# Six decoder and query weight loads, four loads of the first x, and the expert result stored ahead of the next loads

## The chip, the cores and the metric

The kernel runs on one core of a Trainium2 chip. The metric is the device time in microseconds of one execution. The engines meant below are TensorE (PE; its weight loads are PEld), VectorE (DVE), ScalarE (ACT), GpSimd (POOL) and SyncE (SP), which here issues nearly all the transfers. They run side by side and order themselves by semaphores only.

## The reference

Two branches read the layer norm of the same x (2 x 4096 tokens, 512 wide), and both are added to x:

```python
xn = _layernorm(x)                                   # x: (2, 4096, 512)

# attention branch: linear attention with relu features, 32 heads of 16
q, k, v = relu(xn @ qkv_weight.T)
vk   = einsum('bnhe,bnhd->bhed', [v, 1], k)
y    = (vk q)[:D] / ((vk q)[D:] + 1e-15)
attn = y @ proj_weight.T + proj_bias

# feed-forward branch with a mixture of 8 experts, 2 per token
spikes = sigmoid(xn @ enc_w + enc_b)                 # 512 -> 1024
cont   = spikes @ s2c_w + s2c_b                      # 1024 -> 64
comb   = top-2 weights of softmax(relu(cont @ r_w1 + r_b1) @ r_w2 + r_b2)
eo     = relu(cont @ e_w1[e] + e_b1[e]) @ e_w2[e] + e_b2[e]    # 64 -> 512 -> 64
rates  = sigmoid(sum(comb * eo) @ c2s_w + c2s_b)     # 64 -> 1024
dec    = sigmoid(rates @ dec_w + dec_b)              # 1024 -> 512
ffn    = layernorm(dec) * ln_g + ln_b

return x + attn + ffn
```

## The kernel before

Four stages follow one another, with a barrier of all engines between them: `front` (layer norm, encoder, router), `keyvalue` (keys, values and their products; the tokens are scattered by expert into a table of slots in HBM), `experts`, and `decode` (decoder, queries, output). The change lies in `experts`, with one waited number in `decode`.

Matrices are kept as a pair of a rounded value and the rest, so a product is done as two or three matmuls. A weight that is loaded in full (`dec_raw`, `wq_raw`, `c2s_raw`) has to be split first: ScalarE copies a chunk of it into the `_h` tile, then VectorE subtracts that from the raw chunk into the `_l` tile. For `dec` there are 8 chunks and for `wq` 4, each 128 x 512.

**The expert stage.** NS = 39 tiles of 512 slots, each of one expert. An index n counts quarters: tile g = n // 4, quarter j = n % 4. In each quarter PE does `second(n - 3)` (C_O, expert output, two matmuls), `first(n)` (C_H, hidden layer, two matmuls), at j = 0 `turn_in(g + 1)` (four transposes of gathered slots, C_T) and at j = 1 `turn_out(g - 2)` (four transposes of a result, C_Y). ScalarE writes `ch` from C_T, `hidh` from C_H in each quarter and `eo` from C_O at j = 2 (`close`). VectorE writes `cl`, `hidl` in each quarter and at j = 1 the reduction into `yo` (`close_tile(g - 2)`). Each engine's program is one fixed order, so an operation that waits holds everything behind it on its engine. In the first tiles come the last matrix products of the second sequence too (`matrix(n)`).

**Transfers of a tile.** SP issues them in one order, and each waits there for its buffer: `next_expert(g)` (two loads into one of four `wt` buffers, L854 and L856; it waits for the last C_O and the `eo` of tile g - 4), `next_slots(g + 1)` (into one of three `gt` buffers, L847), then the extra loads of some tiles, then `store(g - 6)` (`yo`, one of three buffers, to `eo_scratch`, L1102; it waits for the reduction). `close_tile(g)` on VectorE waits until the store of tile g - 3, which last used the same `yo` buffer, has landed (`eo_stored`).

**Extra loads.** At g = 2: all of `dec_raw` (2 MB), `wq_raw` (1 MB), `bias2` (0.5 MB) and `ln_g` (0.25 MB). At g = 8: `c2s_raw` (0.5 MB) and block 0 of the saved normalised x, `xsd` (2 MB), which `decode` reads first. GpSimd adds the two rows of `bias2` once they are in. The twelve splits are done at the end of tiles 2 to 13, that of `c2s` at the end of tile 16.

Of the kernel before, what the change touches and what calls it, by code (L numbers as in the profile page):

```python
# [19 lines left out]
KC = DIM // P  # L20
# [1051 lines left out]
def experts(nc, d, T, S):  # L1072
    with ExitStack() as ctx:  # L1073
# [9 lines left out]
        DEC = [("dec", c) for c in range(HC)] + [("wq", c) for c in range(KC)]  # L1083

        block = ctx.enter_context(nc.Block())

        @block.sync
        def _(sp):
            def next_slots(g):
                if g >= 3:  # L1090
                    sp.wait_ge(S["tin_done"], g - 2)
                load_slots(sp, d, T, S, g)
# [7 lines left out]
            def store(g):  # L1100
                sp.wait_ge(S["yo_out"], g + 1)
                sp.dma_start(d["eo"][g * BLK:(g + 1) * BLK, :].rearrange("(p j) c -> p j c", j=NT), yo[g % 3][:, :, :])\  # L1102
                    .then_inc(S[f"eo_stored{g % 3}"], 16)

            next_slots(1)
            for g in range(1, NS):
                next_expert(g)
                if g + 1 < NS:
                    next_slots(g + 1)
                if g == 2:  # L1110
                    sp.dma_start(T["dec_raw"][:, :, :], d["dec_w"][:, :].rearrange("p (c n) -> p c n", n=DIM))\
                        .then_inc(S["w_in1"], 16)
                    sp.dma_start(T["wq_raw"][:, :, :], d["wqp"][0].rearrange("p (c n) -> p c n", c=KC))\
                        .then_inc(S["w_in2"], 16)
                    sp.dma_start(T["bias2"][:, :, :], d["bias2"][:, :, :]).then_inc(S["vec_in"], 16)
                    sp.dma_start(T["ln_g"][:, :], d["ln_g"][:, :]).then_inc(S["vec_in"], 16)
                if g == 8:
                    sp.wait_ge(S["ks_out"], BATCH)
                    sp.wait_ge(S["m_done"], BATCH * KC)
                    sp.dma_start(T["c2s_raw"][:, :], d["c2s_w"][:, :]).then_inc(S["w_in3"], 16)  # L1120
                    sp.dma_start(f32(T["xsd"][:, :, :, :]), d["xs"][0]).then_inc(S["xsd_in"], 16)
                if g >= 6:
                    store(g - 6)
            for g in range(NS - 6, NS):
                store(g)
# [9 lines left out]
        def _(act):  # L1135
# [22 lines left out]
            for n in range(LAST + LAG):  # L1158
# [9 lines left out]
                matrix(n)  # L1168
                if j == 3 and 2 <= g < 2 + len(DEC):
                    name, c = DEC[g - 2]  # L1170
                    act.wait_ge(S["w_in1" if name == "dec" else "w_in2"], 32)
                    act.activation(T[name + "_h"][:, c, :], T[name + "_raw"][:, c, :], ACT.Copy).then_inc(S["wh_out"], 1)
                if j == 3 and g == 16:
                    act.wait_ge(S["w_in3"], 32)
                    act.activation(T["c2s"][:, :], T["c2s_raw"][:, :], ACT.Copy).then_inc(S["wh_out"], 1)
# [79 lines left out]
        def _(dve):  # L1255
# [22 lines left out]
            for n in range(LAST + LAG):  # L1278
# [10 lines left out]
                if j == 1 and g >= 2:  # L1289
                    close_tile(g - 2)  # L1290
                if j == 3 and 2 <= g < 2 + len(DEC):
                    name, c = DEC[g - 2]
                    dve.wait_ge(S["wh_out"], W_DEC + g - 1)
                    dve.tensor_tensor(T[name + "_l"][:, c, :], T[name + "_raw"][:, c, :], f32(T[name + "_h"][:, c, :]),
                                      ALU.subtract).then_inc(S["wl_out"], 1)
                if j == 3 and g == 16:
                    dve.wait_ge(S["wh_out"], W_C2S + 1)
                    dve.tensor_tensor(T["c2s"][MOE:P, :], T["c2s_raw"][MOE:P, :], f32(T["c2s"][MOE:P, :]), ALU.subtract)\
                        .then_inc(S["wl_out"], 1)
# [6 lines left out]
def decode(nc, d, T, S, out_dram):  # L1306
    with ExitStack() as ctx:
# [156 lines left out]
        def _(pe):  # L1464
            def query(i, t):
                n = i * NT + t
                if t == 0:
                    pe.wait_ge(S["xsd_in"], 16 * i + 16)
                if t >= 2:
# [345 lines left out]
```

## Time and profile before

| | us |
|---|---|
| Median of 3 runs | 1924.97 |
| Lowest and highest | 1924.58, 1926.62 |
| The profiled execution, its own time | 1925.53 |
| Its span, first to last instruction | 1923.8 |
| PE busy | 1875.3 (97%) |
| DVE busy | 1074.4 (56%) |
| ACT busy | 748.5 (39%) |
| POOL busy | 381.5 (20%) |
| Mean granted TensorE clock | 0.993 |

The sizes of the transfers of a tile, by the page: 513 and 160 KB of weights, 256 KB of slots, 128 KB stored. How to read the profile: a number L1285 is a line of the kernel; a name such as `C_O<-hidh,wt` gives what an instruction writes and reads. "Idle before" is the time for which the engine stood before an instruction, with what released it. A matmul's record lasts longer than its share of the engine, since matmuls overlap: at full clock one of 512 columns starts some 0.23 us after another and is shown with 0.39. PEclk is the granted TensorE clock as a share of 2.4 GHz; 0.5 is the lower level, 1.2 GHz.

### The profile page before, as it was taken

To read this page: it belongs to the slowest core of one execution; us is meant where nothing else is said; L and a number is where in the kernel's file an instruction comes from. 1 tells how busy PE (TensorE), PEld (TensorE's weight loads), DVE (VectorE), ACT (ScalarE), POOL (GpSimd) and SP (SyncE) were. 2 spreads that over 40 slices of the span, in tenths; PEclk is the share of its full clock that TensorE was granted. 3 is DMA by queue.
4 is the path that set the end of the run, shared out by engine and by line. 5 is a ranking of instruction groups with operands and counts; after the bars stand their busy time and mean duration, and the time that the engine had idled before them with its cause. 6 is when DMAs were issued, how large, how long until landed. Compare 5 with 4: busy or idle time off the path is not lost. (4 is left out here: it accounts for less than half of the span.)

```text
span 1923.8 us, 24719 instructions
## 1 busy us (share of the span) xinstructions
PE 1875.3 (97%) x8924; PEld 1555.4 (81%) x8924; DVE 1074.4 (56%) x1999; ACT 748.5 (39%) x1265; POOL 381.5 (20%) x422
## 2 busy tenths in 40 slices
PE   7999999999999999999899989999999999999997
PEld 5888888888788888887688778888888888888886
DVE  6555556553542222222798755666666666666666
ACT  4545555555121222112687613333333333333333
POOL 1000000000004444430000032222222222222221
PEclk9999999999999999999999999999999999999999
DMA  5561333432123223331977522222222222222211
GB/s 211 215 260 67 148 131 116 181 144 91 68 88 115 94 103 117 117 129 37 329 227 236 182 101 72 94 93 93 94 84 83 85 88 94 85 91 94 94 50 66
DMA packets 74824, 233.92 MB, mean 122 GB/s; under 512 B 9856, under 2 KB 15952, under 8 KB 68176
## 3 DMA queue, kind: packets, MB, share of 16 engines
q1 hardware_dynamic: 66432, 219.58, 31.5%
q0 software_dynamic: 8272, 12.76, 2.1%
q8 instruction: 72, 1.18, 0.2%
q14 instruction: 48, 0.39, 0.1%
HBM read 151.95 MB, written 80.36 MB: 121 GB/s over the span
## 5 line engine op out<-in xcount | busy, mean ns | idle before, releaser
L106 PE MATMUL AB_E<-xs,enc_h 128*128 128x512 f32 x512 | 207.3, 405 | 0.0
L108 PE MATMUL AB_E<-xs,enc_h 128*128 128x512 f32 x512 | 200.8, 392 | 0.0
L107 PE MATMUL AB_E<-xs,enc_l 128*128 128x512 f32 x512 | 200.4, 391 | 0.0
L1535 PE MATMUL D_D<-dec_h,rateh 128*128 128x512 f32 x512 | 200.1, 391 | 0.0
L1536 PE MATMUL D_D<-dec_l,rateh 128*128 128x512 f32 x512 | 199.8, 390 | 0.0
L1537 PE MATMUL D_D<-dec_h,ratel 128*128 128x512 f32 x512 | 199.3, 389 | 0.0
L1376 POOL DMA_INDIRECT ga<-eo_scratch,idx x64 | 65.9, 1030 | 656.1 <-DVE ratel L1641 472.4
L581 DVE TENSOR_TENSOR spl<-sp_t,sph 128x512 fp32r<-128x512 f32 x128 | 88.6, 692 | 185.3 <-ACT sph L400 185.2
L900 POOL DMA_INDIRECT slots_scratch<-ctok,idx x128 | 123.4, 964 | 240.2 <-DVE v L1031 120.7
L396 ACT ACTIVATE sp_t<-AB_E,cols 128x512 f32<-128x512 f32 x128 | 88.2, 689 | 193.4 <-PE AB_E L108 193.4
L1413 ACT ACTIVATE q<-D_X 128x512 f32<-128x512 f32 x64 | 38.2, 598 | 256.0 <-PE D_X L1477 256.0
L1431 ACT ACTIVATE rate<-D_Y,cols 128x512 f32<-128x512 f32 x128 | 87.9, 687 | 121.6 <-PE D_Y L1516 121.6
L1641 DVE TENSOR_TENSOR ratel<-rate,rateh 128x512 fp32r<-128x512 f32 x128 | 88.0, 688 | 63.6 <-ACT rateh L1439 63.6
L1604 DVE SCALAR_TENSOR_TENSOR qk<-D_X,ks 128x512 f32<-128x512 f32 x64 | 44.3, 691 | 140.5 <-ACT q L1413 140.5
L106 PEld LDWEIGHTS AB_E<-xs,enc_h 128*128 128x128 f32 x512 | 96.8, 189 | 21.1 <-DVE xs L569 3.3
L108 PEld LDWEIGHTS AB_E<-xs,enc_h 128*128 128x128 f32 x512 | 96.6, 189 | 21.2
L1535 PEld LDWEIGHTS D_D<-dec_h,rateh 128*128 128x128 f32 x512 | 96.1, 188 | 20.9
L1537 PEld LDWEIGHTS D_D<-dec_h,ratel 128*128 128x128 f32 x512 | 96.1, 188 | 20.9
L1536 PEld LDWEIGHTS D_D<-dec_l,rateh 128*128 128x128 f32 x512 | 96.1, 188 | 20.5
L107 PEld LDWEIGHTS AB_E<-xs,enc_l 128*128 128x128 f32 x512 | 97.0, 189 | 17.7
L1285 DVE SCALAR_TENSOR_TENSOR hidl<-C_H,hidh 128x512 fp32r<-128x512 f32 x156 | 103.5, 682 | 7.1 <-ACT hidh L1167 2.8
L1475 PE MATMUL D_X<-wq_h,xsd 128*128 128x512 f32 x256 | 100.3, 392 | 3.0 <-PEq L1073 3.0
(297 smaller groups left out, 4509.8 us busy)
## 6 DMA issues: line engine op xcount, KB each, us to landing
xs_scratch<-xs SPq DMA_DIRECT2D x16, 2048.0 KB, 8.6
xsd<-xs_scratch SPq DMA_DIRECT2D x16, 2048.0 KB, 7.9
xs<-xs_scratch SPq DMA_DIRECT2D x14, 2048.0 KB, 8.2
wt<-ew_scratch SPq DMA_DIRECT2D x39, 513.0 KB, 3.7
x<-in_x SPq DMA_DIRECT2D x16, 1024.0 KB, 5.7
xd<-in_x SPq DMA_DIRECT2D x16, 1024.0 KB, 5.8
out_y<-out SPq DMA_DIRECT2D x64, 256.0 KB, 2.0
slots_scratch<-zt SPq DMA_DIRECT2D x1, 9984.0 KB
```

The source lines that it names most:

```text
L106: pe.matmul(out, w_hi, x_hi, start=start, stop=False)
L107: pe.matmul(out, w_lo, x_hi, start=False, stop=False)
L108: return pe.matmul(out, w_hi, x_lo, start=False, stop=stop)
L396: act.activation(T["sp_t"][:, m % 2, :], bE[m % 2][:, :], ACT.Tanh, bias=T["enc_b"][:, m:m + 1], scale=0.5).then_inc(S["sp_out"], 1)
L581: dve.tensor_tensor(T["spl"][:, n % 3, :], T["sp_t"][:, m % 2, :], f32(T["sph"][:, n % 3, :]), ALU.subtract)\
L900: pool.indirect_dma_start(d["slots"][:, :], bass.IndirectOffsetOnAxis(ap=T["idx2" if second else "idx1"][:, t:t + 1], axis=0), T["ctok"][: ...
L1285: dve.scalar_tensor_tensor(out=hidl[:, n % 4, :], in0=bH[n % 4][:, :], scalar=0.0, in1=f32(hidh[:, n % 4, :]), op0=ALU.max, op1=ALU.subtract)\
L1475: pe.matmul(bX[t % 2][:, :], xs[:, 0, c, o], T["wq_h"][:, c, :], start=(c == 0), stop=False)
L1535: pe.matmul(bD[t][:, :], rateh[:, n % 3, o], T["dec_h"][:, k, :], start=(k == 0), stop=False)
L1536: pe.matmul(bD[t][:, :], rateh[:, n % 3, o], T["dec_l"][:, k, :], start=False, stop=False)
L1537: m = pe.matmul(bD[t][:, :], ratel[:, n % 3, o], T["dec_h"][:, k, :], start=False, stop=(k == HC - 1))
L1641: dve.tensor_tensor(ratel[:, n % 3, :], rate[:, k % 2, :], f32(rateh[:, n % 3, :]), ALU.subtract)\
```

## The change

Four things are done.

- `store` moves ahead of `next_expert` and works on tile g - 5 in place of g - 6; five stores are left for the end in place of six.
- The decoder and query weights are loaded as six parts of two chunks (0.5 MB) at g = 5, 8, 11, 14, 17 and 20, in turns on two semaphores; from the third part on, SP waits first until the splits of the part before the last are done. The splits are in tiles 5, 6, 8, 9, and so on to 20, 21.
- `c2s_raw` is loaded at g = 22 and split in tile 26. `xsd` comes as four parts of 0.5 MB at g = 23, 25, 27 and 29, and the first query of `decode` waits for all four.
- `bias2` and `ln_g` are loaded at g = 31.

What is computed stays the same.

```diff
--- before.py
+++ after.py
@@ -1082,6 +1082,10 @@
         M_AT, KS_AT, m_bank = (4, 5, 6, 7), 8, (bO[1], bY, bT, bY)
         DEC = [("dec", c) for c in range(HC)] + [("wq", c) for c in range(KC)]
 
+        W_PART, C2S_TILE, XS_PART, VEC_TILE = (5, 8, 11, 14, 17, 20), 22, (23, 25, 27, 29), 31
+        SPLIT = {W_PART[k // 2] + k % 2: k for k in range(len(DEC))}
+        C2S_SPLIT = 26
+
         block = ctx.enter_context(nc.Block())
 
         @block.sync
@@ -1102,26 +1106,35 @@
                 sp.dma_start(d["eo"][g * BLK:(g + 1) * BLK, :].rearrange("(p j) c -> p j c", j=NT), yo[g % 3][:, :, :])\
                     .then_inc(S[f"eo_stored{g % 3}"], 16)
 
+            def weight_part(k):
+
+                if k >= 2:
+                    sp.wait_ge(S["wh_out"], W_DEC + 2 * k - 2)
+                name, c = DEC[2 * k]
+                src = d["dec_w"][:, :].rearrange("p (c n) -> p c n", n=DIM) if name == "dec" else \
+                    d["wqp"][0].rearrange("p (c n) -> p c n", c=KC)
+                sp.dma_start(T[name + "_raw"][:, c:c + 2, :], src[:, c:c + 2, :]).then_inc(S[f"w_in{1 + k % 2}"], 16)
+
             next_slots(1)
             for g in range(1, NS):
+                if g >= 5:
+                    store(g - 5)
                 next_expert(g)
                 if g + 1 < NS:
                     next_slots(g + 1)
-                if g == 2:
-                    sp.dma_start(T["dec_raw"][:, :, :], d["dec_w"][:, :].rearrange("p (c n) -> p c n", n=DIM))\
-                        .then_inc(S["w_in1"], 16)
-                    sp.dma_start(T["wq_raw"][:, :, :], d["wqp"][0].rearrange("p (c n) -> p c n", c=KC))\
-                        .then_inc(S["w_in2"], 16)
-                    sp.dma_start(T["bias2"][:, :, :], d["bias2"][:, :, :]).then_inc(S["vec_in"], 16)
-                    sp.dma_start(T["ln_g"][:, :], d["ln_g"][:, :]).then_inc(S["vec_in"], 16)
-                if g == 8:
+                if g in W_PART:
+                    weight_part(W_PART.index(g))
+                if g == C2S_TILE:
                     sp.wait_ge(S["ks_out"], BATCH)
                     sp.wait_ge(S["m_done"], BATCH * KC)
                     sp.dma_start(T["c2s_raw"][:, :], d["c2s_w"][:, :]).then_inc(S["w_in3"], 16)
-                    sp.dma_start(f32(T["xsd"][:, :, :, :]), d["xs"][0]).then_inc(S["xsd_in"], 16)
-                if g >= 6:
-                    store(g - 6)
-            for g in range(NS - 6, NS):
+                if g in XS_PART:
+                    c = XS_PART.index(g)
+                    sp.dma_start(f32(T["xsd"][:, :, c, :]), d["xs"][0][:, :, c, :]).then_inc(S["xsd_in"], 16)
+                if g == VEC_TILE:
+                    sp.dma_start(T["bias2"][:, :, :], d["bias2"][:, :, :]).then_inc(S["vec_in"], 16)
+                    sp.dma_start(T["ln_g"][:, :], d["ln_g"][:, :]).then_inc(S["vec_in"], 16)
+            for g in range(NS - 5, NS):
                 store(g)
             for k in range(3):
                 sp.wait_ge(S[f"eo_stored{k}"], 16 * NS // 3)
@@ -1166,11 +1179,12 @@
                     wait(act, S["e2_done"], n - 3)
                     act.activation(hidh[:, n % 4, :], bH[n % 4][:, :], ACT.Relu).then_inc(S["hidh_out"], 1)
                 matrix(n)
-                if j == 3 and 2 <= g < 2 + len(DEC):
-                    name, c = DEC[g - 2]
-                    act.wait_ge(S["w_in1" if name == "dec" else "w_in2"], 32)
+                if j == 3 and g in SPLIT:
+                    k = SPLIT[g]
+                    name, c = DEC[k]
+                    act.wait_ge(S[f"w_in{1 + k // 2 % 2}"], 32 + 16 * (k // 4))
                     act.activation(T[name + "_h"][:, c, :], T[name + "_raw"][:, c, :], ACT.Copy).then_inc(S["wh_out"], 1)
-                if j == 3 and g == 16:
+                if j == 3 and g == C2S_SPLIT:
                     act.wait_ge(S["w_in3"], 32)
                     act.activation(T["c2s"][:, :], T["c2s_raw"][:, :], ACT.Copy).then_inc(S["wh_out"], 1)
 
@@ -1288,12 +1302,13 @@
                 matrix(n)
                 if j == 1 and g >= 2:
                     close_tile(g - 2)
-                if j == 3 and 2 <= g < 2 + len(DEC):
-                    name, c = DEC[g - 2]
-                    dve.wait_ge(S["wh_out"], W_DEC + g - 1)
+                if j == 3 and g in SPLIT:
+                    k = SPLIT[g]
+                    name, c = DEC[k]
+                    dve.wait_ge(S["wh_out"], W_DEC + k + 1)
                     dve.tensor_tensor(T[name + "_l"][:, c, :], T[name + "_raw"][:, c, :], f32(T[name + "_h"][:, c, :]),
                                       ALU.subtract).then_inc(S["wl_out"], 1)
-                if j == 3 and g == 16:
+                if j == 3 and g == C2S_SPLIT:
                     dve.wait_ge(S["wh_out"], W_C2S + 1)
                     dve.tensor_tensor(T["c2s"][MOE:P, :], T["c2s_raw"][MOE:P, :], f32(T["c2s"][MOE:P, :]), ALU.subtract)\
                         .then_inc(S["wl_out"], 1)
@@ -1465,7 +1480,7 @@
             def query(i, t):
                 n = i * NT + t
                 if t == 0:
-                    pe.wait_ge(S["xsd_in"], 16 * i + 16)
+                    pe.wait_ge(S["xsd_in"], 16 * KC + 16 * i)
                 if t >= 2:
                     pe.wait_ge(S["prod_out"], n - 1)
                 else:
```

## Rows read from the trace of the kernel before

**Rows 1.** The page: span, and busy time of each engine.

```profile
span 1923.8 us, 24719 instructions
PE 1875.3 (97%) x8924; PEld 1555.4 (81%) x8924; DVE 1074.4 (56%) x1999; ACT 748.5 (39%) x1265; POOL 381.5 (20%) x422
```

**Rows 2.** Stretches: PE, PEld, DVE, ACT, POOL busy us (instructions), PEclk, DMA share, GB/s.

```profile
923.69:930.68 6.99, 5.19 (x27) 3.50 (x25) 4.55 (x7) 4.36 (x8) 1.29 (x1) 1.00 1.03 393
...
935.31:939.89 4.58, 4.58 (x25) 3.75 (x24) 4.38 (x8) 3.85 (x8) 0.00 (x0) 1.00 0.77 240
...
949.06:953.65 4.59, 4.59 (x25) 3.74 (x24) 3.08 (x5) 3.88 (x8) 0.00 (x0) 1.00 1.05 411
953.65:963.77 10.12, 6.40 (x25) 5.06 (x24) 5.73 (x10) 3.96 (x8) 0.00 (x0) 0.83 0.82 284
...
1000.39:1005.82 5.43, 4.88 (x25) 3.71 (x24) 5.00 (x8) 4.07 (x7) 0.00 (x0) 1.00 0.78 228
...
1010.42:1014.98 4.56, 4.56 (x26) 3.74 (x24) 3.77 (x7) 3.35 (x6) 0.00 (x0) 1.00 0.73 237
```

**Rows 3.** Waits of the expert stage: total us, times, longest us.

```profile
PE C_O L1235 <- DVE hidl L1285: 4.4, 3, 3.7
DVE yo L1273 <- DMA eo_scratch<-yo: 4.4, 1, 4.4
...
PE C_H L1224 <- DMA wt<-ew_scratch: 0.7, 1, 0.7
```

**Rows 4.** Timeline at both stops of PE: start us, us, instruction [idle before].

```profile
928.58 0.39 PE L1236 MATMUL C_O<-hidl,wt 128*128 128x512 f32 x1
...
929.71 0.50 PE L1224 MATMUL C_H<-ch,wt 128*128 128x512 f32 x1 [0.74 <-DMA wt<-ew_scratch]
...
930.68 0.55 PE L1199 MATMUL C_T<-ident,gt 128*128 128x128 f32 x3 [0.24 <-DMA gt<-slots_scratch]
...
953.65 0.60 PE L1199 MATMUL C_T<-ident,gt 128*128 128x128 f32 x4
...
956.63 0.69 DVE L1273 TENSOR_REDUCE yo<-C_Y 128x256 f32<-128x512 f32 x1 [4.42 <-DMA eo_scratch<-yo]
...
957.97 0.79 PE L1235 MATMUL C_O<-hidh,wt 128*128 128x512 f32 x1 [3.72 <-DVE hidl L1285]
```

**Rows 5.** SP's issues around 945 and 1000 us, from its timeline.

```profile
944.38 1.34 SPq L856 DMA_DIRECT2D wt<-ew_scratch  x1
...
946.71 0.43 SPq L1121 DMA_DIRECT2D xsd<-xs_scratch  x1
947.18 0.43 SPq L1102 DMA_DIRECT2D eo_scratch<-yo  x1
...
999.77 0.35 SPq L854 DMA_DIRECT2D wt<-ew_scratch  x1
...
1000.69 0.42 SPq L847 DMA_DIRECT2D gt<-slots_scratch  x1
1001.16 0.43 SPq L1102 DMA_DIRECT2D eo_scratch<-yo  x1
```

**Rows 6.** Landings: store at 947.2; then stores and slots, 1000 to 1090; weights, 914:923.

```profile
DMA to landing us min/median/max: 9.3/9.3/9.3
...
DMA to landing us min/median/max: 3.4/4.0/5.1
...
DMA to landing us min/median/max: 3.9/4.2/5.2
...
DMA to landing us min/median/max: 9.5/11.8/13.8
```

**Rows 7.** ACT's eo and DVE's reduction in the tile that begins at 995.83.

```profile
998.30 0.69 ACT L1154 ACTIVATE eo<-C_O,wt 128x512 f32<-128x512 f32 x1 [0.27 <-PE C_O L1236]
...
998.90 0.67 DVE L1273 TENSOR_REDUCE yo<-C_Y 128x256 f32<-128x512 f32 x1
```

**Rows 8.** POOL's only instruction in the expert stage, from the timeline.

```profile
926.85 1.29 POOL L1132 TENSOR_TENSOR bias<-bias 128x512 f32<-128x512 f32 x1 [71.08 <-DMA ln_g<-in_ln_g]
```

## The prediction

> **What bounds the kernel now.** I read the page first: PE is busy for 97% of the span [rows 1], so time can only be won where PE stands idle or runs slowly. The change touches the expert stage alone, so the next view is PE cut there into stretches, from one block of transposes of gathered slots (C_T, one per tile of 512 slots) to the next [rows 2]. An undisturbed tile takes 4.58 us with PE busy throughout. Three stretches stand out: tile 2 (6.99 us), tile 8 (10.12 us) and tile 17 (5.43 us). Tiles 0 and 1 also hold the start and the second sequence's matrix work, which the change leaves alone.
>
> The waits and the timeline name the causes. In tile 8, PE waits 3.72 us for hidl, which VectorE makes late because its reduction into yo stood 4.4 us waiting for a store of eo to land [rows 3, 4]. PE then restarts slowly: the clock over the stretch is 0.83 on average against 1.00 in its neighbour, which is a part of the stretch at the lower of the two levels (1.2 GHz), and it fell right after PE had been idle [rows 2, 4]. In tiles 2 and 3, PE waits 0.74 us for expert weights and 0.24 us for slots [rows 3, 4]. Both are DMA lateness, and SP's list says why. The store was issued at 947.18, right behind a 2 MB load of xsd at 946.71, and took 9.3 us to land, where 4.0 us is the median later in the stage [rows 5, 6]. The weights that tile 3 wants were issued at 915 us, behind 3.75 MB of decoder and query weights and vectors, and the worst of that group landed after 13.8 us [rows 6].
>
> **The change part by part.**
>
> *The store ahead of the next loads.* Before, the result of tile m is stored when SP has issued the loads for tile m+6; after, ahead of those for tile m+5. How much room does that give? In an undisturbed tile (16) that begins at 995.83 us, the loads go out at 999.77 and the store of tile 13 at 1001.16, 5.3 us after the start of the tile [rows 5]. That buffer is wanted two tiles later, at the place where tile 16 has its reduction, 3.1 us in [rows 7]: 2 x 4.58 + 3.1 - 5.3 = 7.0 us from issue to need. Store 2 had less: one weight issue took 1.34 us instead of the usual 0.35, the c2s and xsd issues stood before it, and it went out 5.0 us before VectorE wanted it (at about 952.2; the row's start less its wait) [rows 4, 5]. After the change a store goes out as soon as its reduction has ended, 3.7 us into tile m+2 [rows 7], and is wanted 3.1 us into tile m+5: 3 x 4.58 - 0.6 = 13.1 us. Even the 9.3 us of the delayed store would fit. So tile 8 should come down to 4.58: a gain of 10.12 - 4.58 = 5.54 us [rows 2], of which 3.7 is the wait and the rest the slow restart. What is late next in tile 8? PE's next operands (weights, slots) cause no wait there now even under the burst, and their burst goes too.
>
> *What the store's wait delays.* SP now waits for the reduction before it may issue the loads; queued behind it are the two weight loads, the slots and any part. Before, SP was released by eo, which ended at 998.99, and issued at 999.77, 0.78 later [rows 5, 7]. After, the reduction ends at 999.57, the store takes about 0.45 and the same 0.78 follows: about 1000.8, so the loads are 1.0 us later. The tightest are the slots: now 1000.69, then 1001.7, 5.9 us into the tile, wanted three tiles later: 13.7 - 5.9 = 7.8 us. They land in 4.2 us, at worst 5.2 in the quiet part [rows 6]. This leaves 2.6 us, so I cost the delay at nothing. If that cover were gone, the wait of tiles 2 and 3 is the nearest price.
>
> *Weights in six parts.* Removed at tile 2: 3 MB of loads and 0.75 MB of vectors. The two waits of tiles 2 and 3 then go. PE's starts give their worth: one C_H follows another after 0.23 us at full pace, and after the C_O at 928.58 the next C_H should start at 928.81 and, two products on, C_T at 929.27. It started at 930.68 [rows 4]. The gain is 1.41 us. The operands behind are ready (hidl and ch of that tile were done before), so nothing else should be late by much. I take 1.41, bounds 0 and 1.41. The matrix work that also lengthens tile 2 is untouched and stays.
>
> The twelve splits on ScalarE and VectorE keep their number and size, and only their tiles change (two, then one without). The tile at 935.31, with a split, takes 4.58 and the one at 1010.42, without, takes 4.56 [rows 2], so moving them is worth zero. The c2s split moves from tile 16 to tile 26. It is followed by the long stretch of tile 17, 5.43 us, which is 0.86 over a plain tile; the same loss should appear after tile 26. Net zero; bounds -0.86 and +0.86.
>
> *What the parts do to the queue.* An undisturbed tile moves 240 GB/s x 4.58 us = 1.10 MB [rows 2]. A part adds 128 x 2 x 512 x 4 bytes = 0.52 MB, together 1.62 MB or 355 GB/s over the tile, and the vectors add 0.79 MB, 412 GB/s. The stretch before the stall moved 411 GB/s [rows 2]. A part therefore delays what is behind it by at most 0.52 MB / 411 GB/s = 1.3 us (1.9 for the vectors) and the backlog is gone within the tile or the next one. The slots would land in at most 5.2 + 1.3 = 6.5 us (7.1), against 7.8. Cost zero, upper bound one miss of 1.41 us in each of 12 places. A last guard: the wait before part k asks for splits that were done two tiles earlier, so it holds up nothing. Seven more issues on SP at some 0.45 us each lie in SP's idle time.
>
> Here a rule of the Trainium skill speaks against the change. "DMA: Bandwidth & Descriptors" (section Anatomy of one DMA) fits a transfer as 2.0 us plus bytes over 436 GB/s, and the same page asks for transfers of at least 1 MiB. By that fit, as an estimate, ten parts of 0.5 MiB instead of 2, 1 and 2 MiB take 32 us instead of 18, 14 us more, and if all of that stood on the path the kernel would end near 1932 us. The trace shows transfers overlapping in the queue, not adding up: the stretch of 411 GB/s holds expert weights of a quarter of that size, and smaller stores, beside xsd [rows 2].
>
> *POOL's bias sum* (one operation of 1.29 us [rows 8]) moves to about tile 28. Nobody in the stage waits for it. If it kept VectorE out for its whole length, VectorE's free time per plain tile (4.56 - 3.77 = 0.8 us [rows 2]) would leave 0.5 us. I take zero, bound 0.5.
>
> *First x in four parts.* It is wanted only when the next stage starts, and the last part is issued in tile 26 of 39. Zero.
>
> **The sum.** 5.54 + 1.41 = 6.95 us off. The profiled execution took 1925.53 us, of which the span is 1923.8; it is 0.56 us above the median 1924.97 of the timed runs. 1925.53 - 6.95 = 1918.58 for a profiled execution, and 1918.0 for the median.
>
> **The rivals.** *Only the large stall goes.* Behind the weights of tile 3 another operand is late, or the gain there is given back: 1924.97 - 5.54 = 1919.4. Against it: the rows show everything else ready. *Some parts miss.* One to three of the twelve loads behind a part come late at 1.41 us each: 1919.4 to 1922.2. For it: SP's issues are sometimes 1 us longer than usual [rows 5], and the margin behind the vectors is only 0.7. *The stall moves.* The change doesn't do what it says: PE's stop in tile 8 has another cause, or the wait for a store returns at the x parts. Then 1.4 us or nothing is won: 1923.6 to 1925.0. Against it: 9.3 us from 947.18 ends at 956.5, and VectorE's reduction starts at 956.63 [rows 4, 5]. *Slower: the queue fills up.* If the queue can't carry much over the 240 GB/s of a plain tile, the load behind each of the 12 places is late (six weight parts, c2s, four x parts, the vectors): 12 x 1.41 = 16.9 us, 1934.9 in place of 1918.0. It decides once slots take over 7.8 us to land, and the kernel is slower by over 0.2% from eight such places on. The skill's 1 MiB rule stands beside this rival. Against it: 393 and 411 GB/s in two stretches [rows 2].
>
> **How the numbers follow.** Forecast 1918.0 with chance 0.70 (1917 to 1919); only the large stall 0.10; some misses 0.08; the stall moves 0.08; slower 0.04. About 0.2%, 3.85 us, is what a measurement of this kernel can tell from no change. Faster by more (under 1921.1) takes the first two and most of the third: 0.84. Within: 0.11. Slower: 0.05. For the range, the low end is the forecast less the 0.86 of tile 17, should it vanish, and less a run's scatter of some 0.7: 1916.4. The high end takes in two misses and a little scatter: 1921.2. What is left out is the stall that moves and the slower case.
>
> **What would show it.** The stretch of tile 8 at 4.6 us with a clock of 1.00 and no wait of the yo reduction for a store shows the first term; no PE wait for wt or gt in tile 3, and a stretch of about 5.6 us for tile 2, the second. One stretch of about 5.4 us should stand after tile 26. Loads issued 1 us later within a tile show the cost that I hid, and slots landing in under 7.8 us that the cover holds. I am wrong if a stretch with a part is longer than 4.6 us, or if PE stops anywhere between tiles 19 and 30 other than behind the c2s split.

## The result, and the profile after

| | before | after |
|---|---|---|
| Median of the runs of this comparison (6 each), us | 1926.99 | 1918.55 |
| Lowest and highest, us | 1924.58, 1930.12 | 1916.57, 1920.02 |
| The profiled execution, its own time, us | 1925.53 | 1919.66 |
| Its span, us | 1923.8 | 1917.9 |
| Mean granted TensorE clock | 0.993 | 0.992 |

The ratio of the times is 0.9957, with a 95% interval of 0.9947 to 0.9967: faster by 0.43%, of a kernel whose runs scatter by some 3 us to either side. The forecast was 1918.0, in a range of 1916.4 to 1921.2. (Three more runs of the kernel before on the chip of this comparison raised its median from the 1924.97 that the prediction started from.)

The first lines of the page of the kernel after. PE is busy 1.9 us less than in [rows 1] and the span is 5.9 us shorter, so 4 us of idle time have gone.

```profile
span 1917.9 us, 24726 instructions
PE 1873.4 (98%) x8924; PEld 1554.3 (81%) x8924; DVE 1074.9 (56%) x1999; ACT 748.8 (39%) x1265; POOL 382.4 (20%) x422
```

The stretches from one C_T to the next, columns as in [rows 2]: tiles 2, 3, 8, 24 and 27.

```profile
924.23:929.82 5.59, 4.76 (x27) 3.72 (x26) 3.35 (x6) 3.84 (x7) 0.00 (x0) 1.00 0.34 105
929.82:934.40 4.58, 4.58 (x25) 3.75 (x24) 3.80 (x7) 3.35 (x6) 0.00 (x0) 1.00 0.79 255
...
952.67:957.24 4.57, 4.57 (x26) 3.75 (x25) 3.81 (x7) 3.47 (x7) 0.00 (x0) 1.00 0.83 265
...
1025.74:1030.30 4.56, 4.56 (x25) 3.75 (x24) 3.80 (x7) 3.35 (x6) 0.00 (x0) 1.00 1.00 337
1039.44:1044.85 5.41, 4.86 (x25) 3.71 (x24) 5.00 (x8) 4.07 (x7) 0.00 (x0) 1.00 0.92 308
```

Tile 8 takes 4.57 us where it took 10.12, tile 2 takes 5.59 where it took 6.99 [rows 2]. The long stretch that stood after the c2s split in tile 17 now stands in tile 27, with 5.41 us for 5.43. Tile 24 holds an x part and 337 GB/s and is not longer for it. All other tiles from 3 on lie between 4.56 and 4.59 us.

All that PE waits for in the expert stage after (total us, times, longest). Neither of the DMA waits of [rows 3] is left, and VectorE's wait for a store is gone too. PEq stands for the barrier at the start of the stage.

```profile
PE C_T L1213 <- PEq L861: 1.6, 1, 1.6
PE C_H L1238 <- issue: 1.5, 1, 1.5
PE C_Y L1223 <- ACT ks L729: 0.8, 1, 0.8
PE C_Y L1223 <- ACT eo L1167: 0.8, 1, 0.8
PE C_O L1249 <- DVE hidl L1299: 0.6, 1, 0.6
PE C_Y L723 <- DVE ml L751: 0.5, 1, 0.5
```

SP's issues in tile 4, which begins at 934.40 us, and then how long the slots took to land from 925 us to the end of the stage:

```profile
938.17 0.33 SPq L1106 DMA_DIRECT2D eo_scratch<-yo  x1
939.33 0.35 SPq L854 DMA_DIRECT2D wt<-ew_scratch  x1
...
940.24 0.42 SPq L847 DMA_DIRECT2D gt<-slots_scratch  x1
...
DMA to landing us min/median/max: 3.9/5.0/6.6
```

The store goes out 3.8 us into the tile, the weights 4.93 and the slots 5.84: the delay of 1.0 us against [rows 5] that the prediction put down to the new place of the store. The slots land after 6.6 us at the most, against the 7.8 us of room that the prediction worked out, and the stores after 6.3 us at the most.

**Where 5.9 us come from.** C_T to C_T, the two traces differ in tile 8 by 5.55 us, in tile 2 by 1.40, and in all others from tile 3 to the end of the stage by 0.26 together. That is 7.2 us. Another 0.33 us was won ahead of the stage, where nothing was changed. And 1.64 us were lost in places that the change doesn't touch: 0.87 in the first two stretches of the stage and 0.77 after the start of the next. The clock shows what happened there. After:

```profile
907.49:910.92 3.43, 1.98 (x6) 1.32 (x7) 1.74 (x3) 0.60 (x1) 0.00 (x0) 0.52 0.52 128
910.92:916.92 6.00, 6.00 (x24) 5.00 (x23) 4.10 (x7) 3.37 (x6) 0.00 (x0) 0.71 1.02 362
...
1100.53:1110.00 9.47, 8.92 (x30) 6.95 (x31) 3.25 (x7) 1.36 (x3) 4.50 (x5) 0.73 0.78 265
```

and before:

```profile
907.82:910.67 2.85, 1.40 (x7) 0.87 (x8) 1.52 (x3) 0.60 (x1) 0.00 (x0) 0.91 0.53 124
910.67:916.38 5.71, 5.71 (x24) 4.68 (x23) 4.22 (x7) 3.34 (x6) 0.00 (x0) 0.75 1.01 363
...
1107.20:1116.70 9.50, 8.96 (x33) 7.01 (x34) 3.99 (x8) 1.79 (x3) 4.97 (x6) 0.82 0.76 262
```

Both stages start behind a barrier at which PE is idle (1.6 and 3.0 us), and the granted clock then falls to its lower level (1.2 GHz) for a while. In this execution after, it stayed there longer: 0.52 and 0.71 in the first two stretches against 0.91 and 0.75, and 0.73 against 0.82 after the second barrier. (The last rows of both cover about the same time, so there the loss shows in the work and not in the length: the 13th product of the stage starts 5.16 us after the first one, where it was 4.41 before.) In another profiled execution of the same kernel (the second set below), the same first stretches took 3.07 and 5.71 us, the 13th product behind the second barrier started after 4.40 us, and the span was 1915.2 at a mean clock of 0.995. So this is scatter between executions and no effect of the change: 5.55 + 1.40 + 0.26 + 0.33 - 1.64 = 5.90.

### The profile page after: what moved, and what is told of

It reads as the page before. It is cut to its first block and busy times, and to the rows that moved or that the text cites. A ratio compares the mean times of both kernels' runs of the same rounds, so it can differ in the third digit from the quotient of the medians.

```text
span 1917.9 us, 24726 instructions
## 1 busy us (share of the span) xinstructions
PE 1873.4 (98%) x8924; PEld 1554.3 (81%) x8924; DVE 1074.9 (56%) x1999; ACT 748.8 (39%) x1265; POOL 382.4 (20%) x422
```

## The experiments

In all of them the kernel before ran on the same chip, and each ratio is to it. Store only, loads only, weights only and a part in every tile share one set of runs of before (median 1926.47 us); the second set of after, c2s in halves and the two with the whole x share another (1926.34), and the other four a third (1926.42). An interval reaches some 2 to 3 us to either side, so medians that lie closer together than that are not told apart; such readings rest on the stretches. The stretches are those of one profiled execution each, C_T to C_T; what is not named was 4.5 to 4.65 us (tiles 0 and 1 aside, and tile 27 or 17 with its c2s split, 5.4).

| kernel | median us | ratio (95% interval) | stretches that stand out, us |
|---|---|---|---|
| before | 1926.99 | 1 | tile 2: 6.99; 8: 10.12 |
| after | 1918.55 | 0.9957 (0.9947 to 0.9967) | tile 2: 5.59 |
| after, second set | 1918.64 | 0.9962 (0.9949 to 0.9975) | 2: 5.58 |
| store only | 1922.73 | 0.9984 (0.9975 to 0.9993) | 2: 6.63; 8: 8.04; 9: 6.21 |
| loads only | 1917.22 | 0.9955 (0.9942 to 0.9969) | 2: 5.58 |
| weights only | 1927.24 | 1.0001 (0.9991 to 1.0010) | 2: 5.59; 8: 11.85; 31: 6.17 |
| a part in every tile | 1920.29 | 0.9969 (0.9959 to 0.9979) | 2: 5.60; 31: 5.96; 32 to 36: 4.7 each |
| c2s in halves | 1918.82 | 0.9958 (0.9946 to 0.9970) | 2: 5.59; 27: 4.62; 29: 4.67 |
| whole x at 23 | 1921.20 | 0.9972 (0.9962 to 0.9983) | 2: 5.59; 23: 7.94 |
| whole x at 23, old store | 1923.78 | 0.9986 (0.9977 to 0.9995) | 2: 5.59; 23: 10.35 |
| four parts together at 23 | 1922.70 | 0.9979 (0.9968 to 0.9991) | 2: 5.59; 23: 7.75 |
| x in halves | 1918.58 | 0.9962 (0.9948 to 0.9976) | 2: 5.59 |
| x in halves, old store | 1922.49 | 0.9979 (0.9970 to 0.9989) | 2: 5.59; 23: 5.52; 27: 8.24; 31: 5.10 |
| whole weights at 5 | 1923.45 | 0.9980 (0.9970 to 0.9990) | 2: 5.59; 5: 7.50 |

**My theory** after the result: both stops of PE come from bytes queued ahead of what it needs next. What counts for each transfer is the time from its issue to its need against the time that the bytes ahead of it take; how the loads are cut matters only through that. **The rivals**: the store's place alone made tile 8 long; the parts alone cure all and the store's place is of no account; the sort of transfer (one large one) and not the bytes is what delays; the gain is in the move away from tiles 2 and 8, whose surroundings are special.

### Each half of the change by itself

Store only, on the kernel before:

```diff
             for g in range(1, NS):
+                if g >= 5:
+                    store(g - 5)
                 next_expert(g)
...
-                if g >= 6:
-                    store(g - 6)
-            for g in range(NS - 6, NS):
+            for g in range(NS - 5, NS):
```

> Only the store moves ahead of the next loads; all extra loads stay whole and where they were. Theory A, the store's place is all that made tile 8 long: tile 8 falls from 10.1 to 4.6 us and nothing takes its place, 5.5 us less than before. Theory B, the burst of 2.5 MB (c2s and the first x) hits the next operands: the slots issued at 949.4 in the kernel before landed some 10 us later, at about 959.5, while an undelayed tile 9 would want them at 958.2 and the loads now go out 1.0 us later, so PE waits 1.3 to 2.3 us there, plus a slow restart of up to 1.6 us: 2 to 4 us less than before. Both: tile 2 stays at 7.0 us with its waits for weights and slots, as those come from the burst at tile 2.

Measured: 0.9984, some 3 us less than before (1.3 to 4.8 by the interval), where the whole change brings 8. Theory B. In the trace the reduction waits no more, but PE does, at the end of the stretch of tile 8: SP's issues first, then PE's instructions with their idle time before them, then the stretch of tile 9 (columns as in [rows 2]).

```profile
948.66 0.43 SPq L1123 DMA_DIRECT2D xsd<-xs_scratch  x1
...
950.96 0.49 SPq L856 DMA_DIRECT2D wt<-ew_scratch  x1
...
961.34 0.50 PE L1224 MATMUL C_H<-ch,wt 128*128 128x512 f32 x1 [2.41 <-DMA wt<-ew_scratch]
...
962.71 0.97 PE L1199 MATMUL C_T<-ident,gt 128*128 128x128 f32 x4 [0.64 <-DMA gt<-slots_scratch]
...
962.71:968.92 6.21, 6.21 (x24) 5.19 (x25) 3.33 (x6) 3.56 (x7) 0.00 (x0) 0.73 0.68 227
```

The weights issued 2.3 us behind the whole x took 10.3 us, and PE stood 2.41 us for them and 0.64 for the slots. The stretch of tile 8 is still 8.04 us, and that of tile 9, 6.21 with no wait in it: PE runs the start of it at the lower clock (0.73 on average). In the kernel before these took just as long (up to 10.2 us for weights issued at 948.95 and 10.1 for the slots) but could not be seen, since PE was stopped for the store meanwhile. Tile 2 stayed long, at 6.63. In this trace tiles 8 and 9 together take 14.25 us, where they took 14.68 before, so the store alone is worth 0.4 us there and 0.8 over the whole stage. The timed runs say more, and the trace, of the slowest of the eleven, does not show where the rest is.

Loads only, on the kernel after:

```diff
             for g in range(1, NS):
-                if g >= 5:
-                    store(g - 5)
                 next_expert(g)
...
+                if g >= 6:
+                    store(g - 6)
-            for g in range(NS - 5, NS):
+            for g in range(NS - 6, NS):
```

> The parts and their places as in the changed kernel, but the store behind the loads, for tile g - 6, as before. Theory A, splitting and spreading alone cure both stops: every stretch from tile 3 on is 4.57 us but for that behind the c2s split, and the time equals the changed kernel's (6 us less than before), with stores landing in at most 6.6 us against 7.0 of room. Theory B, the store's place matters too: behind a part a store lands more than 7.0 us after its issue, VectorE's reduction waits again, and one or more tiles get longer by 1 us or more; 3 us less than before, or nothing.

Measured: 0.9955, the same as the change within the intervals, and the same stretches. Theory A. The stores' landing from 925 us on, and VectorE's waits for a store:

```profile
DMA to landing us min/median/max: 1.7/5.3/6.7
...
DVE yo L1287 <- DMA eo_scratch<-yo: 0.8, 2, 0.5
```

The 7.0 us of room that the prediction worked out hold for a tile without an extra load. Where x or the vectors are issued first, the store leaves up to 1 us later: the store behind the vectors landed after 6.4 us and the reduction waited 0.48 us for it, so the room there was 6.0 us. Another reduction waited 0.27 us behind a part of x. Neither wait reached PE. So cutting and spreading the loads carry the whole gain that can be measured, and the store's new place adds only margin here.

Weights only, on the kernel with the loads only: the first x whole and beside c2s at tile 8 again.

```diff
-        W_PART, C2S_TILE, XS_PART, VEC_TILE = (5, 8, 11, 14, 17, 20), 22, (23, 25, 27, 29), 31
+        W_PART, C2S_TILE, XS_PART, VEC_TILE = (5, 8, 11, 14, 17, 20), 8, (23, 25, 27, 29), 31
...
                     sp.dma_start(T["c2s_raw"][:, :], d["c2s_w"][:, :]).then_inc(S["w_in3"], 16)
+                    sp.dma_start(f32(T["xsd"][:, :, :, :]), d["xs"][0]).then_inc(S["xsd_in"], 16)
-                if g in XS_PART:
-                    c = XS_PART.index(g)
-                    sp.dma_start(f32(T["xsd"][:, :, c, :]), d["xs"][0][:, :, c, :]).then_inc(S["xsd_in"], 16)
```

The first query waits for one load of x again.

> The decoder and query weights in six parts and the vectors late, but c2s and the whole first x (2.5 MB) still at tile 8 and the store as before. Theory A, the two stops are independent: only the second term of the sum, tile 2 at 5.6 in place of 7.0 us, 1.4 us less than before, and the long tile 8 stays at about 10.1 us. Theory B, they are linked (what piled up in the queue at tile 2 makes tile 8 late too): tile 8 is shorter by several us as well.

Measured: 1.0001, no gain at all. Tile 2 gave its 1.4 us, tile 8 took 1.7, and tile 31 another 1.6. SP's issues, VectorE's reduction and PE's restart of tile 8, and VectorE's reduction of tile 31:

```profile
945.08 0.43 SPq L1116 DMA_DIRECT2D dec_raw<-in_dec_w  x1
...
946.03 0.43 SPq L1129 DMA_DIRECT2D xsd<-xs_scratch  x1
946.51 0.67 SPq L1106 DMA_DIRECT2D eo_scratch<-yo  x1
...
957.14 0.69 DVE L1285 TENSOR_REDUCE yo<-C_Y 128x256 f32<-128x512 f32 x1 [6.14 <-DMA eo_scratch<-yo]
...
958.48 0.80 PE L1247 MATMUL C_O<-hidh,wt 128*128 128x512 f32 x1 [5.44 <-DVE hidl L1297]
...
1066.42 0.69 DVE L1285 TENSOR_REDUCE yo<-C_Y 128x256 f32<-128x512 f32 x1 [2.05 <-DMA eo_scratch<-yo]
```

I had overlooked that part 1 of the weights has its place at g = 8 as well: it queues up with c2s and x, 3.0 MB in place of 2.5, the store behind them waits longer, and VectorE's wait is 6.14 us in place of 4.42 [rows 4]. Tile 8 rises from 10.12 to 11.85. And behind the vectors a store in its old place came late by 2.05 us and made tile 31 long, where in the kernel with the loads only the reduction waited 0.48 us and no tile was longer: there the store took 6.4 us, here 8.0, with 6.0 of room in both. Why it took longer here the runs don't show. So the old place stands on the edge, and neither theory is right as it was put: the stops have one cause, bytes ahead, and add up where they meet.

### Size against place

The whole first x by itself at tile 23, store ahead:

```diff
-                if g in XS_PART:
-                    c = XS_PART.index(g)
-                    sp.dma_start(f32(T["xsd"][:, :, c, :]), d["xs"][0][:, :, c, :]).then_inc(S["xsd_in"], 16)
+                if g == 23:
+                    sp.dma_start(f32(T["xsd"][:, :, :, :]), d["xs"][0]).then_inc(S["xsd_in"], 16)
...
-                    pe.wait_ge(S["xsd_in"], 16 * KC + 16 * i)
+                    pe.wait_ge(S["xsd_in"], 16 * i + 16)
```

> The changed kernel with the first x as one load of 2 MB at tile 23 (issued in tile 20), the store ahead of the loads. Theory A, with the store ahead a whole x does no harm once it stands alone: the next weights are issued some 3.6 us behind it, it takes about 9.3 us to land, and they land 2 us later, after 7.6 us against 8.3 of room: tiles 20 to 25 stay at 4.57 us and the time is that of the changed kernel. Theory B, as where only the store was moved: weights and slots land after some 10 us, PE waits about 2 us in tile 22 or 23 and restarts slowly, 2 to 4 us more than the changed kernel.

Measured: 0.9972 against 0.9962, which the intervals don't tell apart; the trace does, with tile 23 at 7.94 us. Theory B, but without the slow restart; my sum for A was wrong. SP's issues, PE's wait, the landings of all the weights, and the stretch of tile 23:

```profile
1014.97 0.43 SPq L1132 DMA_DIRECT2D xsd<-xs_scratch  x1
...
1018.70 0.34 SPq L856 DMA_DIRECT2D wt<-ew_scratch  x1
...
1029.53 0.50 PE L1237 MATMUL C_H<-ch,wt 128*128 128x512 f32 x1 [2.86 <-DMA wt<-ew_scratch]
...
DMA to landing us min/median/max: 3.5/4.1/10.8
...
1022.40:1030.34 7.94, 5.00 (x25) 3.53 (x24) 4.41 (x7) 3.35 (x6) 0.00 (x0) 1.00 1.00 341
```

The weights behind the x took 10.8 us and not 7.6: I had added 2 us to the 9.3 that the small store behind the x took [rows 6], but the x itself was 12.3 us under way here. The clock stays at 1.00 behind this wait, and nearly all that the tile is too long is the wait itself.

The same with the store in its old place, that is the edit of "loads only" on top:

> As the kernel with the whole first x at tile 23, but the store back behind the loads, for tile g - 6. Theory A, the stop of the kernel before is made by a store queued right behind the whole x: the store lands after some 9.3 us against 7.0 of room, so VectorE's reduction waits about 2.3 us in tile 22 and PE stops there, 2 to 4 us more than the changed kernel (less than the 5.5 us of before, where SP's issues came 2 us late and c2s stood beside it). Theory B, the stop belonged to tile 8 alone (the second sequence's matrix work or c2s beside it): no stretch gets longer than 4.6 us.

Measured: 0.9986, tile 23 at 10.35 us. This is the stop of the kernel before, made again in another tile, without matrix work near it and with c2s issued a tile earlier and not in the same one. Theory A, though 5.8 us and not 2 to 4:

```profile
1013.50 0.43 SPq L1130 DMA_DIRECT2D xsd<-xs_scratch  x1
1013.97 0.43 SPq L1106 DMA_DIRECT2D eo_scratch<-yo  x1
...
1025.05 0.69 DVE L1286 TENSOR_REDUCE yo<-C_Y 128x256 f32<-128x512 f32 x1 [4.60 <-DMA eo_scratch<-yo]
...
1026.39 0.50 PE L1248 MATMUL C_O<-hidh,wt 128*128 128x512 f32 x1 [3.92 <-DVE hidl L1298]
...
1021.87:1032.22 10.35, 6.43 (x25) 5.09 (x24) 5.14 (x9) 3.57 (x6) 0.00 (x0) 0.84 0.79 264
```

The store left 0.5 us behind the x, landed after 11.0 us, the reduction waited 4.60 us and PE 3.92, and the rest of the 5.8 us is the restart (a mean clock of 0.84, and PE busy for 6.43 us in place of 4.57). With the store ahead the same load costs 3.4 us. Here the store's place is worth 2.4 us by the trace.

The four parts, all issued at tile 23:

```diff
-                if g in XS_PART:
-                    c = XS_PART.index(g)
-                    sp.dma_start(f32(T["xsd"][:, :, c, :]), d["xs"][0][:, :, c, :]).then_inc(S["xsd_in"], 16)
+                if g == 23:
+                    for c in range(KC):
+                        sp.dma_start(f32(T["xsd"][:, :, c, :]), d["xs"][0][:, :, c, :]).then_inc(S["xsd_in"], 16)
```

> The changed kernel with the four parts of the first x issued one behind the other at tile 23, store ahead of the loads: split, but not spread. Theory A, what delays the next operands is the number of bytes queued ahead of them: as with the whole x, weights issued 3 us behind land after 9 to 11 us against 8.3 of room and one tile (23) takes 7 to 8 us, some 3.4 more. Theory B, it is the one large transfer with its long rows: cut in four, the loads behind it land in under 8.3 us and no tile gets longer.

Measured: 0.9979, tile 23 at 7.75 us, against 7.94 with one load. Theory A: cutting alone is worth nothing. The way is a little different. SP's issues, and PE's wait:

```profile
1013.15 3.80 SPq L1133 DMA_DIRECT2D xsd<-xs_scratch  x4
...
1018.55 0.36 SPq L854 DMA_DIRECT2D wt<-ew_scratch  x1
...
PE C_H L1238 <- DMA wt<-ew_scratch: 2.8, 1, 2.8
```

The four issues held SP for 3.8 us, so the store and the weights left later (1018.55, 5.4 us behind the first part, where it was 3.2 us behind the whole x) and then took 8.6 us at most; their arrival is as late as behind the whole load.

Two halves of 1 MB at tiles 23 and 27, store ahead:

```diff
-                if g in XS_PART:
-                    c = XS_PART.index(g)
-                    sp.dma_start(f32(T["xsd"][:, :, c, :]), d["xs"][0][:, :, c, :]).then_inc(S["xsd_in"], 16)
+                if g in (23, 27):
+                    c = (g - 23) // 2
+                    sp.dma_start(f32(T["xsd"][:, :, c:c + 2, :]), d["xs"][0][:, :, c:c + 2, :]).then_inc(S["xsd_in"], 16)
...
-                    pe.wait_ge(S["xsd_in"], 16 * KC + 16 * i)
+                    pe.wait_ge(S["xsd_in"], 16 * 2 + 16 * i)
```

> The changed kernel with the first x in two halves of 1 MB at tiles 23 and 27, store ahead. A part of 0.5 MB brought the slots' landing from 4.2 to at most 6.6 us, 2.4 us more; the whole x of 2 MB brought it to 11.2, 7.0 us more. If the delay follows the bytes (theory A), 1 MB gives some 4 us more: slots after about 8.2 us against 7.8 of room and weights after about 7.9 against 8.3, so no wait or up to 0.7 us of it. Theory B, anything over 0.5 MB is too much: two tiles of 6 us or more each.

Measured: 0.9962, and no stretch stands out. Landings of the weights and of the slots:

```profile
DMA to landing us min/median/max: 3.6/4.2/8.0
...
DMA to landing us min/median/max: 4.0/4.8/8.2
```

8.0 and 8.2 us were expected as 7.9 and 8.2, so between 0.5 and 2 MB the landing does follow the bytes. No wait came of it, so the room for the slots is 0.4 us more than the 7.8 that I worked out, or more.

And the halves with the store behind the loads:

> As with halves of 1 MB at tiles 23 and 27, but the store behind the loads, for tile g - 6. The store was 11.0 us under way behind the whole x, 6.5 behind a part, and has 7.0 us of room. Theory A, this is where the store's place pays: behind 1 MB it lands after 8 to 9 us, VectorE's reduction waits 1 to 2 us, of which 0.5 to 1.5 reach PE, in two tiles; 1 to 4 us more than with the store ahead. Theory B, the store's place never matters once the loads are cut: no tile gets longer.

Measured: 0.9979 against 0.9962, tiles 23, 27 and 31 at 5.52, 8.24 and 5.10 us. PE's waits for hidl and VectorE's for a store:

```profile
PE C_O L1249 <- DVE hidl L1299: 2.9, 4, 1.8
...
DVE yo L1287 <- DMA eo_scratch<-yo: 5.2, 4, 2.5
```

Theory A. Here is what the store's move is for: VectorE waits four times for a store in its old place. A wait of 0.39 us behind a part of the weights costs nothing. Behind the two halves of 1 MB it waits 1.35 and 2.51 us, behind the vectors 0.93, and PE loses 4.3 us in these three tiles (0.95 + 2.83 + 0.53). With the store ahead it loses nothing.

All the weights, whole, at tile 5:

```diff
-                if g in W_PART:
-                    weight_part(W_PART.index(g))
+                if g == 5:
+                    sp.dma_start(T["dec_raw"][:, :, :], d["dec_w"][:, :].rearrange("p (c n) -> p c n", n=DIM))\
+                        .then_inc(S["w_in1"], 16)
+                    sp.dma_start(T["wq_raw"][:, :, :], d["wqp"][0].rearrange("p (c n) -> p c n", c=KC))\
+                        .then_inc(S["w_in2"], 16)
...
-                    act.wait_ge(S[f"w_in{1 + k // 2 % 2}"], 32 + 16 * (k // 4))
+                    act.wait_ge(S["w_in1" if name == "dec" else "w_in2"], 32)
```

> The changed kernel with all of the decoder and query weights (3 MB) in two loads at tile 5 and their splits where they are, x and c2s in parts, store ahead. Theory A, bytes queued ahead decide: 3 MB at once delays the weights and slots of the next tile past 8.3 and 7.8 us, as 2 MB of x did by 3.4 us; tile 5 or 6 takes 8 to 10 us, 3.4 to 6 us more than the changed kernel. Theory B, moving them away from tile 2, where the stage starts with short leads, was enough: no stretch over 4.6 us.

Measured: 0.9980, tile 5 at 7.50 us with this wait in it:

```profile
PE C_H L1241 <- DMA wt<-ew_scratch: 2.7, 1, 2.7
```

So moving them away from tile 2 isn't enough; they have to be cut and spread. At 2.9 us the loss was under the 3.4 to 6 that I expected, and under the 3.4 of the 2 MB of x: weights and slots landed after 10.2 us at most behind these 3 MB, and after 10.8 and 11.2 behind the x. So the size of the load alone doesn't fix the landing. From the first issue of the load to the landing that PE waited for, 368 GB/s were moved here and 351 there, and in the kernel with the x c2s had been issued 4.5 us ahead of it. How much each of these does was not tried. Nor did any run issue the urgent loads from another engine, so whether they are late through their place in SP's queue or through the shared DMA engines stays open.

### How full the queue may be

An x part in each of the tiles 23 to 38:

```diff
-                if g in XS_PART:
-                    c = XS_PART.index(g)
-                    sp.dma_start(f32(T["xsd"][:, :, c, :]), d["xs"][0][:, :, c, :]).then_inc(S["xsd_in"], 16)
+                if g >= 23:
+                    c = (g - 23) % KC
+                    if g >= 27:
+                        sp.wait_ge(S[f"xp{c}"], 16 * ((g - 23) // KC))
+                    sp.dma_start(f32(T["xsd"][:, :, c, :]), d["xs"][0][:, :, c, :]).then_inc(S[f"xp{c}"], 16)
...
-                    pe.wait_ge(S["xsd_in"], 16 * KC + 16 * i)
+                    for c in range(KC):
+                        pe.wait_ge(S[f"xp{c}"], 64)
+                    if i:
+                        pe.wait_ge(S["xsd_in"], 16 * i)
```

> The changed kernel with an x part of 0.5 MB loaded in every tile from 23 to 38 (each part of the first x four times), 16 loads in place of 4: 355 GB/s asked of the queue tile after tile. Theory A, the queue has room: slots land in at most 7.8 us, all stretches stay at 4.57 us, time within 0.5 us of the changed kernel. Theory B, the queue fills up: a little backlog is added in each tile, landings grow from tile to tile past 7.8 us, and from some tile on PE waits in each, 1.4 us in each of up to 16, so 5 to 20 us slower than the changed kernel.

Measured: 0.9969 against 0.9962 of the change in its second set; the intervals overlap, so the time doesn't tell. The trace does. Stretches of tiles 22, 31 and 32:

```profile
1014.58:1019.15 4.57, 4.57 (x26) 3.75 (x24) 4.40 (x8) 3.76 (x7) 0.00 (x0) 1.00 1.04 348
...
1056.54:1062.50 5.96, 4.84 (x25) 3.66 (x24) 4.42 (x7) 3.35 (x6) 1.29 (x1) 1.00 1.04 358
1062.50:1067.21 4.71, 4.71 (x25) 3.57 (x24) 3.33 (x6) 3.36 (x6) 0.00 (x0) 1.00 1.05 341
```

For nine tiles (22 to 30) 308 to 350 GB/s go through at a DMA share of 1.02 to 1.05 and PE loses nothing. Then the vectors (0.79 MB) come on top, the backlog they leave isn't worked off again, tile 31 takes 5.96 us and each tile after it 4.7, where PE's weight loads wait 0.2 to 0.3 us for `wt` and `gt`. So both theories hold a part: the queue carries a part in each tile, but with nothing to spare. The 411 GB/s that I took for its limit belong to a stretch filled by one load of 2 MB; here no tile gets over 358.

### A version with the c2s split in halves

```diff
-        C2S_SPLIT = 26
+        C2S_SPLIT = (26, 28)
...
-                    act.activation(T["c2s"][:, :], T["c2s_raw"][:, :], ACT.Copy).then_inc(S["wh_out"], 1)
+                    h = C2S_SPLIT.index(g)
+                    o = slice(h * HID // 2, (h + 1) * HID // 2)
+                    act.activation(T["c2s"][:, o], T["c2s_raw"][:, o], ACT.Copy).then_inc(S["wh_out"], 1)
```

and likewise for VectorE's subtraction.

> The changed kernel with the split of c2s done in two halves of 512 columns, at the end of tiles 26 and 28. Theory A, the 0.85 us that tile 27 is too long come from the double-width copy and subtraction (1.05 and 1.22 us) that VectorE's free time of 0.8 us in a tile doesn't cover: with halves of 0.6 and 0.7 us, like the twelve splits of the weights, tiles 27 and 29 take 4.57 us and the profiled stage is 0.85 us shorter, 0.9 us less than the changed kernel. Theory B, PE waits there for something else (the loading of c2s, or the x part of that tile): the long tile stays at 5.4 us.

Tiles 27 and 29:

```profile
1040.86:1045.48 4.62, 4.62 (x25) 3.71 (x24) 4.44 (x8) 3.74 (x7) 0.00 (x0) 1.00 0.93 291
...
1050.07:1054.74 4.67, 4.67 (x26) 3.71 (x24) 4.47 (x8) 3.75 (x7) 0.00 (x0) 1.00 0.81 266
```

4.62 and 4.67 in place of 5.41 and 4.56: theory A by the trace, though 0.7 us less in the two tiles and not 0.85. The timed ratio, 0.9958 (0.9946 to 0.9970) beside 0.9962 (0.9949 to 0.9975), can't tell it from the kernel after. Whether it beats that kernel in time stays open.

## Why the prediction was right, step by step

- *The stop of tile 8, 5.54 us.* Measured 5.55. The wait that was named was the real one, and was made again at will (whole x at 23 with the old store). But the term was credited to the wrong part of the change. The store's 13.1 us of room do not bring tile 8 to 4.58, and the reason given, that weights and slots "cause no wait there now even under the burst", was wrong: they caused none only because the store's stop hid them. The store alone won 2.1 us in tile 8 and lost 1.6 in tile 9 to the restart; the cut loads alone won all 5.5 us. The figure held because the burst went too, which the same paragraph said in half a sentence.
- *Tiles 2 and 3, 1.41 us.* Measured 1.40.
- *The store's wait costs the loads 1.0 us.* Measured 0.99 (4.93 against 3.94 us into the tile). Costed at nothing, and rightly, with 7.8 us of room by the prediction's sum (8.2 or more by the halves) and 6.6 as the worst landing (expected: 6.5, and 7.1 behind the vectors).
- *The splits moved, worth zero.* In the trace after, tiles 3 to 16 are some 0.01 us shorter on average, with and without a split; with what else differs by a hundredth or so that makes 0.26 us in all, not in the sum.
- *c2s, zero.* 5.43 became 5.41, in tile 27 as foretold. That its double width is the reason is shown by the halves.
- *What the parts do to the queue.* No miss in 12 places. The step's 411 GB/s was too high a limit for this mix: with a part in every tile no stretch got over 358. It did no harm, since a part comes in every second or third tile.
- *POOL's sum*, zero: it ran across tiles 30 and 31 at 4.57 us each.
- *The sum, 6.95 us.* 1925.53 - 6.95 = 1918.58 was expected of a profiled execution and 1919.66 measured. The 1.1 us between them are the 0.26 and 0.33 us above on one side and 1.64 us of lower clock behind the two barriers on the other. The forecast for the median was 1918.0, and 1918.55 was measured. That the two lie so close is in part luck: the forecast started from 1924.97, and from the 1926.99 that before took in the comparison the same 6.95 us would have led to 1920.0. The ratio's interval stands for a gain of 6.4 to 10.2 us, which 6.95 lies within, near its lower end.
- *The rival of the stall that moves* was nearer than its price said. With the loads cut but in larger pieces, the wait for a store does come back (x in halves with the old store), at the very place that the rival named. *The rival of the full queue* didn't come true. The experiment with a part in every tile shows where it begins: after nine parts in a row, when the vectors come on top.
- *Fits as in the Trainium skill.* The page "DMA: Bandwidth & Descriptors" of the Trainium skill asks for at least 1 MiB a transfer (section Bandwidth). The rates behind that rule, and the fit that the prediction took from the same page, are given there for transfers issued from GpSimd, which the prediction left out; here SP issues them. No run here shows a gain from the rule: x in halves of 1 MB and in quarters of 0.5 MB took 1918.58 and 1918.64 us, and the smaller parts did not bring the kernel near 1932 us.

## What to carry to other kernels

A transfer that nobody waits for can still stop the critical engine, through what is queued behind it: for each operand that is loaded a few tiles ahead, compare the time from issue to need with its own landing time plus the time that the bytes ahead of it take. Cut such a load into pieces that fit and spread them; cutting without spreading, or moving without cutting, left a stop of about 3 us here. And where two operands share a burst, the later one hides behind the stop of the first, so a repair of one shows the other.

## What the runs showed of the hardware

- Landing time grows with the bytes ahead. Slots that land after 4.2 us at the median took 6.6 at most behind parts of 0.5 MB, 8.2 behind 1 MB and 11.2 behind 2 MB. Behind 3 MB of weights it was 10.2, so the size alone doesn't give the figure.
- With a part of 0.5 MB in every tile, 308 to 358 GB/s went through at a DMA share of 1.02 to 1.06; up to 421 were seen with the large weight loads in the stretch of tile 1 before.
- SP isn't free to issue without end: four loads of 0.5 MB in a row held it for 3.8 us, where one takes 0.43 to 0.63.
- What a stop of PE costs beyond its length depends on the clock behind it. Behind waits of 3.72 us (tile 8 before), 3.92 (tile 23, whole x, old store) and 1.84 (tile 27, x in halves, old store) the granted clock was at its lower level for a while (0.83, 0.84 and 0.79 on average over the stretch), and PE was busy 6.4 us in each stretch for work that takes 4.6 to 4.9 elsewhere. Behind the three waits for weights with the store ahead (2.86, 2.81 and 2.67 us) it stayed at 1.00, and PE was busy 4.8 to 5.0 us. So the length of a wait doesn't tell by itself whether the clock falls.
- Behind the same two barriers, one profiled execution lost 1.64 us more to the lower clock than another.
